# Two banks for the gate broadcasts and three weighted buffers in the last stage of a fused transformer kernel

**Profiler page.** How to read it: one execution, slowest core, us unless ns; L and a number is a source line. 1 busy time by engine, 2 the same in 40 slices (tenths; PEclk the granted TensorE clock), 3 DMA queues, 4 the chain that set the end, 5 groups by cost and what they waited for, 6 DMA issues and landing times. The chain is left out here.

```text
span 565.3 us, 8466 instructions; the slowest of 8 cores (558.1 to 565.3 us)
## 1 busy us (share of the span) xinstructions
PE 447.3 (79%) x3064; PEld 250.4 (44%) x3064; DVE 334.3 (59%) x670; ACT 275.6 (49%) x708; POOL 133.1 (24%) x103
## 2 busy tenths in 40 slices
PE   1478989761899889989997987378978878689885
PEld 1134434320566556656575765224534433224223
DVE  1434774741787999889888997721545432642341
ACT  1313323320799889968987874044422314342430
POOL 0093070310130137415720282230010010000000
PEclk9978999995699999999999999559667556899997
DMA  8940000196059019602910000000000000000001
GB/s 231 332 141 0 1 2 0 33 151 67 1 120 133 2 44 141 72 1 80 158 17 2 1 3 1 0 2 0 2 0 0 1 0 0 1 1 1 0 0 29
DMA packets 22297, 25.04 MB, mean 44 GB/s; under 512 B 3184, under 2 KB 21616, under 8 KB 21744
## 3 DMA queue, kind: packets, MB, share of 16 engines
q1 hardware_dynamic: 22256, 24.50, 22.3%
HBM read 19.38 MB, written 5.11 MB: 43 GB/s over the span
## 5 line engine op out<-in xcount | busy, mean ns | idle before, releaser
L971 ACT ACTIVATE a_e<-a_s,a_nmx 128x384 f32<-128x384 f32 x192 | 111.5, 595 | 15.3 <-DVE a_nmx L1053 14.9
L1053 DVE TENSOR_REDUCE a_nmx<-a_s 128x2 f32<-128x768 f32 x96 | 91.2, 951 | 10.7 <-PE a_s L840 10.2
L850 PE MATMUL a_t<-w,a_e 128*128 128x128 f32 x576 | 86.5, 282 | 8.5 <-DVE a_dt L1081 7.0
L850 PEld LDWEIGHTS a_t<-w,a_e 128*128 128x128 f32 x576 | 68.1, 144 | 29.4 <-DVE a_dt L1081 11.6
L1719 DVE TENSOR_TENSOR k_gw<-k_gl,k_w 128x768 f32<-128x768 f32 x32 | 30.5, 954 | 48.7 <-PE k_a L1475 38.4
L1664 ACT ACTIVATE k_gl<-k_l 128x768 f32<-128x768 f32 x36 | 29.1, 811 | 50.5 <-PE k_l L1581 50.5
L1081 DVE COPY a_dt<-a_t 128x384 f32<-128x384 f32 x96 | 51.8, 540 | 0.5 <-PE a_t L850 0.3
L979 ACT COPY a_dt<-a_t 128x384 f32<-128x384 f32 x96 | 47.6, 496 | 7.4 <-PE a_t L850 7.3
L840 PE MATMUL a_s<-n_ke,n_qe 96*128 96x384 bf16 x96 | 25.5, 351 | 21.3 <-SPq L764 16.4
L971 ACT ACTIVATION_READ_ACCUMULATOR a_e<-a_s,a_nmx 128x1 f32 x192 | 41.7, 217 | 0.0
L1581 PE MATMUL k_l<-k_hTr,w 64*128 64x384 f32 x144 | 39.6, 610 | 1.6 <-ACT k_r1wTf L1619 1.6
(11 more groups left out here) (367 smaller groups left out, 784.8 us busy)
## 6 DMA issues: line engine op xcount, KB each, us to landing
n_scratch<-n_parts SPq DMA_DIRECT2D x16, 288.0 KB, 3.5
w<-pack_dram SPq DMA_DIRECT2D x1, 3920.0 KB, 32.2
n_qe<-n_scratch SPq DMA_DIRECT2D x12, 192.0 KB, 7.1
n_ke<-n_scratch SPq DMA_DIRECT2D x12, 192.0 KB, 9.2
a_qe<-n_scratch SPq DMA_DIRECT2D x12, 192.0 KB, 6.0
a_ke<-n_scratch SPq DMA_DIRECT2D x12, 192.0 KB, 7.6
x_r<-x_dram SPq DMA_DIRECT2D x1, 2048.0 KB, 12.3
t_x<-x_dram SPq DMA_DIRECT2D x1, 2048.0 KB, 22.1
```

The lines of the kernel that those rows point to most:

```text
L850: mm = pe.transpose(t_ps[m][:, 128 * j:128 * j + 128], E[u % 3][:, m, 128 * j:128 * j + 128], W("ident"))
L971: a = act.activation(E[u % 3][:, m, :], s_ps[u % 2][:, m, 0:L], ACT.Exp, bias=nmx[:, u % 4, m:m + 1], accum_out=Z[k][:, u, m:m + 1])
L1053: v.tensor_reduce(nmx[:, u % 4, :], s_ps[u % 2][:, :, 0:L], AX_X, ALU.max, negate=True).then_inc(s["mx"], 1)
```

**Starting point.**

- median of 3 runs: 568.46 us (567.54 to 569.87)
- the profiled execution's own time: 567.03 us
- span of its slowest core (core 1): 565.3 us; cores 558.1 to 565.3
- TensorE matmul busy: 447.3 us, 79%
- VectorE busy: 334.3 us, 59%
- ScalarE busy: 275.6 us, 49%
- `gw` product, line 1719: 32 times, 954 ns each; 48.7 us idle before it

**Computes.**

```python
def _L0_ffn_ref(x, ...):        # first expert layer: 4 experts, top 2, and a shared MLP
    h = relu(relu(x @ eW1 + eb1) @ eW2 + eb2);  all_out = h @ eW3 + eb3
    gates = softmax(x @ gW + gb); topv, topi = top_k(gates, 2); topw = softmax(topv)
    return shared(x) + sum(take(all_out, topi) * topw)

def _L1_attn_ref(x, ...):       # BATCH = 1, 64 groups of one channel each
    y = group_norm(...)         # one channel a group: its result is the bias alone
    return (y * silu(x @ wg)) @ wo + bias

def _L1_ffn_ref(x, ...):        # second expert layer: 8 experts of width 256, top 2, and a shared one
    shared = gelu(x @ W1s + b1s) @ W2s + b2s
    rw = softmax(x @ Wr); topw, topi = top_k(rw, 2); topw = topw / sum(topw)
    mask = one_hot(topi) * topw, summed
    h = gelu(einsum('bsd,edf->bsef', x, W1p) + b1p)
    return shared + einsum('bsed,bse->bsd', h @ W2p + b2p, mask)

h = h + _L0_ffn_ref(_layernorm(h), ...)
h = h + _L1_attn_ref(_layernorm(h), ...)
h = h + _L1_ffn_ref(_layernorm(h), ...)
```

**Modification.** The routing logits move from their own bank into the bank of the token-major outputs (`o_ps`), and a count of both kinds of use makes TensorE wait until the previous user has been read. The bank that comes free becomes a second `w_ps`; broadcasts alternate between the two, and each waits for the broadcast two before it rather than one. `gw` has three buffers rather than two, indexed by a count over all experts and images. The order of the steps, and each instruction's shape, stay as they are.

```diff
+    BOTH_AT = bank_users(ORDER, {"r0_logits": 1, "r1_logits": 1, "f_out": 1, "g_out": 1, "x_out": 1})
...
-        gw = [sb(f"gw{k}", [128, 2, L]) for k in range(2)]
+        gw = [sb(f"gw{k}", [128, 2, L]) for k in range(3)]
...
-        t_ps = ps("t", [128, 512])
-        w_ps, a_ps, o_ps = ps("w", [128, 512]), ps("a", [128, 512]), ps("o", [128, 512])
+        w_ps = [ps(f"w{k}", [128, 512]) for k in range(2)]
+        a_ps, o_ps = ps("a", [128, 512]), ps("o", [128, 512])
-        logits_ps = t_ps[:, 0:PT * E1].rearrange("p (a b) -> p a b", b=E1)
+        logits_ps = o_ps[:, 0:PT * E1].rearrange("p (a b) -> p a b", b=E1)
...
-                    src = gw[e % 2] if e < E1 else gl[(NE * n + e) % 3]
+                    src = gw[(E1 * n + e) % 3] if e < E1 else gl[(NE * n + e) % 3]
...
+                def token_bank(step, n):
+                    before = [use for use, at in BOTH_AT.items() if at < BOTH_AT[step, n, 0]]
+                    wait_for(pe, s["h"], len([use for use in before if use in O_AT]))
+                    wait_for(pe, s["t_used"], len([use for use in before if use in T_AT]))
...
# the first product of to_tokens and of g_out
-                    wait_for(pe, s["h"], O_AT[step, n, 0])
+                    token_bank(step, n)
...
# the logits
-                        wait_for(pe, s["t_used"], T_AT[step, n, 0])
+                        token_bank(step, n)
...
# the expert steps on TensorE (f_l3 and g_gate in the same way)
                         if e < E1:
-                            wait_for(pe, s["w_used"], W_AT[step, n, 0])
-                            pe.matmul(w_ps[:, 0:L], pick1[:, 128 * e:128 * e + 128], wTb["r1"][:, n], start=True, stop=True)\
+                            at = W_AT[step, n, 0]
+                            wait_for(pe, s["w_used"], at - 1)
+                            pe.matmul(w_ps[at % 2][:, 0:L], pick1[:, 128 * e:128 * e + 128], wTb["r1"][:, n], start=True, stop=True)\
                                 .then_inc(s["w_ps"], 1)
...
# the products on VectorE
-                        if tile >= 2:
-                            m, f = divmod(tile - 2, E1)
+                        if tile >= 3:
+                            m, f = divmod(tile - 3, E1)
                             v.wait_ge(s["x_l2"], NE * m + f + 1)
-                        v.tensor_tensor(gw[e % 2][:, :, :], gl[(NE * n + e) % 3][:, :, :],
-                                        w_ps[:, 0:L].unsqueeze(1).broadcast_to([128, 2, L]), ALU.mult).then_inc(s["w_used"], 1)
+                        v.tensor_tensor(gw[tile % 3][:, :, :], gl[(NE * n + e) % 3][:, :, :],
+                                        w_ps[W_AT[step, n, 0] % 2][:, 0:L].unsqueeze(1).broadcast_to([128, 2, L]), ALU.mult).then_inc(s["w_used"], 1)
```

More of the change, by code:

```diff
@@ L1546, in _ @@
                         for q in range(2):
-                            wait_for(pe, s["w_used"], W_AT[step, n, q])
-                            pe.matmul(w_ps[:, 0:L], pick0[:, 128 * q:128 * q + 128], wTb["r0"][:, n], start=True, stop=True)\
+                            at = W_AT[step, n, q]
+                            wait_for(pe, s["w_used"], at - 1)
+                            pe.matmul(w_ps[at % 2][:, 0:L], pick0[:, 128 * q:128 * q + 128], wTb["r0"][:, n], start=True, stop=True)\
                                 .then_inc(s["w_ps"], 1)
@@ L1564, in _ @@
                         for i in range(PER):
-                            wait_for(pe, s["w_used"], W_AT[step, n, i])
-                            pe.matmul(w_ps[:, 0:L], W("glg", 0, 128, rows=64), hT["g"][0:64, PER * n + i], start=True, stop=True).then_inc(s["w_ps"], 1)
+                            at = W_AT[step, n, i]
+                            wait_for(pe, s["w_used"], at - 1)
+                            pe.matmul(w_ps[at % 2][:, 0:L], W("glg", 0, 128, rows=64), hT["g"][0:64, PER * n + i], start=True, stop=True).then_inc(s["w_ps"], 1)
                     if step == "g_out":
                         pe.wait_ge(s["w_used"], W_AT["g_gate", n, PER - 1] + 1)
-                        wait_for(pe, s["h"], O_AT[step, n, 0])
+                        token_bank(step, n)
                         for j in range(PT):
@@ L1651, in _ @@
                             act.wait_ge(s["w_ps"], W_AT[step, n, i] + 1)
-                            act.activation(th[:, PER * n + i], w_ps[0:64, 0:L], ACT.Tanh, scale=0.5).then_inc(s["th"], 1)
+                            act.activation(th[:, PER * n + i], w_ps[W_AT[step, n, i] % 2][0:64, 0:L], ACT.Tanh, scale=0.5).then_inc(s["th"], 1)
                     if step in GELU:
@@ L1700, in _ @@
                                 v.wait_ge(s["l_ps"], L_AT[step, n - 2, 0] + 1)
-                            v.tensor_tensor(h2w[n % 2][:, q], h2[n % 2][:, q], w_ps[:, 0:L], ALU.mult).then_inc(s["w_used"], 1)
+                            v.tensor_tensor(h2w[n % 2][:, q], h2[n % 2][:, q], w_ps[W_AT[step, n, q] % 2][:, 0:L], ALU.mult).then_inc(s["w_used"], 1)
                     if step == "g_gate":
@@ L1704, in _ @@
                             v.wait_ge(s["sg"], i + 1)
-                            v.scalar_tensor_tensor(y[0:64, i], w_ps[0:64, 0:L], halfb[:, :], sg[:, i], ALU.mult, ALU.mult)\
+                            v.scalar_tensor_tensor(y[0:64, i], w_ps[W_AT[step, n, i - PER * n] % 2][0:64, 0:L], halfb[:, :], sg[:, i], ALU.mult, ALU.mult)\
                                 .then_inc(s["w_used"], 1)
```

**Estimate beforehand.** The prediction took a TensorE-VectorE handshake to bound the expert steps, closing at 2.28 us. Gains of 9.5 + 3 + 1 less 1 make 12.5 us off 568.5, so 556.0 us, between 550 and 562.5.

**Effect.** Change in run time: -2.7%.

| | before | after |
|---|---|---|
| median of 4 runs | 569.16 us (567.54 to 570.60) | 554.38 us (551.48 to 554.81) |
| profiled execution's own time | 567.03 us | 554.81 us |
| span of the slowest core | 565.3 us (core 1) | 552.9 us (core 4) |

The ratio is 0.973, 95% interval 0.9686 to 0.9774. The cores' spans now lie between 540.5 and 552.9 us.

The account below looks back on a forecast made before the run.

Parts of the forecast that it names:

- The loop: Expert steps: TensorE's broadcast waits for VectorE's copy, 0.43 us true stall; a 2.28 us step would take 1.85.
- Slack on both edges of the loop: Expert steps: two banks and three weighted buffers give both edges a step of slack, so TensorE sets the pace.
- 22 regular steps, 9.5 us: Expert steps: about 22 of the 32 weighted steps run in the stalled pattern, 22 x 0.43 = 9.5 us gained.
- One broadcast behind other VectorE work, 1 us: One broadcast waited 3.6 us for a copy standing behind other VectorE work; 1 us of it returns.
- The gate stage, 3 us: Gate stage: its second broadcast waited 3.3 us for the first tile's product; two such waits give 3 us together.
- Sharing the bank costs at most 1 us: Shared bank: an output waits for VectorE to read the routing logits, costing 1 us at most.
- The clock is the doubt: TensorE's clock, 0.50 from 460 to 470 us: a dip that moves or grows gives or takes several us.
- the forecast's way to a slower end: Around the second pair's routing, two half-clock stretches, 8 us longer each, outweigh the gain, for 572 us; slower: chance 0.03.

**Why the prediction was right, and where its reasons were not.**

The forecast was 556.0 us, from 550 to 562.5; the measured time is 554.38 us beside 569.16 before, ratio 0.973 (0.9686 to 0.9774). The main cause is the second PSUM bank of the gate broadcasts, the small matmuls that TensorE writes into `w_ps`: with it and only two weighted buffers the kernel took 551.7 us, with three buffers and one bank 569.5 us. With two banks TensorE hardly waits any more for VectorE to read the last broadcast: of the 12.9 us that went between the first and the last broadcast of the second expert layer on the slowest profiled cores, 11.4 were its idle time (15.5 to 4.1 us), and 1.4 came from the clock.

The sum landed near the measured time partly by luck: one of its large terms was too large and a small one too small. Below, `x3:0` is the broadcast of expert 3 of the second expert layer for image 0 of a core's four images.

- **The loop.** The forecast said that in a regular expert step TensorE's broadcast waits for VectorE's product, 0.43 us of true stall, so that a step of 2.28 us would take 1.85. It takes 1.91 us, with TensorE never waiting. The mechanism held; the stall was 0.37 us, as 0.55 us rather than 0.5 of the idle time of the weight loads is there without any stall.
- **Slack on both edges of the loop.** The forecast gave the gain to the second bank and the third weighted buffer together. The buffer wasn't needed. With the second bank alone a step takes 1.91 us. The second layer needs a product that was begun a step earlier, so VectorE may wait for its buffer (27.3 us in all in that run) at no cost that shows. With the third buffer alone a step takes 1.91 to 1.97 us as well, since the product may begin at the GELU's end; there the gain is confined to the regular steps, and the kernel took 569.5 us. Either cut opens the regular loop, and only the bank opens the rest.
- **22 regular steps, 9.5 us.** This term was mis-sized. About 12 steps had the full pattern, 12 x 0.37 = 4.4 us. Together with the less regular ones, where the stall was longer (`x0` to `x1` of images 2 and 3: 1.97 to 1.11 us each), the steps of images 1 to 3 that got shorter gave 6.9 us. Two steps at half clock took 2.8 us of it back, so 4.1 us were left. Seen by engine, the idle time of TensorE there fell from 5.5 us to nothing.
- **One broadcast behind other VectorE work, 1 us.** Too small, and by luck this made up for the term above. In image 0 VectorE's normalization and routing stand between two products. A broadcast that waits for the product waits for them as well; with two banks TensorE goes one step ahead. The four steps from `x3:0` to `x7:0` took 17.2 us before and 11.9 after, 5.2 us less, partly as stalls are gone (one of 1.6 us among them) and partly as the clock returned to its full level some 10 us earlier. Over image 0, up to the second broadcast of image 1, the idle time fell from 10.0 to 4.1 us and the clock gave 3.0 us. With the old wait in all expert steps the kernel took 562.3 us, 7.9 more than the changed one. With the old wait in image 0 alone it took 555.7 us, 1.3 more and within the spread of the runs: part of those stalls is absorbed by VectorE's routing chain, which sets the end of image 0's stretch either way. What decides when the clock returns stays open: with the same old waits in image 0 it came back 20 us after the first broadcast on some cores and 27 on others.
- **The gate stage, 3 us.** TensorE's two waits there were 2.1 us each before and are gone, 4.2 us rather than 3. But the changed kernel with the gate's wait put back took 554.2 us (ratio 0.9683 to 0.9794 of the kernel before): the 4.2 us were lost where the waits stand, and the stretches at half clock behind them were shorter. So with the other waits gone no part of the measured gain can be put down to the gate, to within some 3 us of noise.
- **Sharing the bank costs at most 1 us.** Right: with the shared bank alone one output waits 0.65 us longer, and the kernel took 571.5 us beside 570.6, ratio 1.0006 (0.9984 to 1.0029). The Trainium skill ("PSUM — Partial Sum Buffer", "PSUM bank collisions raise a hardware error") asks for semaphores by bank and quadrant, or simply by bank, rather than by address. The kernel's guard of the shared bank by one count of both uses keeps to that, and its price here is the 0.65 us.
- **The clock is the doubt.** Right in kind: it moved parts by 1 to 4 us either way, and not by the 16 us of the forecast's way to a slower end. The same changed kernel had 87.9 us between its first and last broadcast on one core and 92.5 on another.

What stays open is how the 14.8 us divide between the places of the change. Put back one at a time, the parts don't add up: 0.0 us for the gate's wait, 1.3 for the wait in image 0, 7.9 for the wait in all expert steps. The half-clock stretches moved in each of these runs. With all expert steps waiting again the kernel was still 8.7 us faster than the kernel before, with three weighted buffers, the gate stage and the first expert layer as changed; what each of these gives there was not measured. The first expert layer's use of the second bank was never put back alone; on the two profiled cores a pair of its broadcasts, with the matmuls that use them, took 2.14 us rather than 2.65 and 2.47 rather than 2.75 at full clock.

**What to carry to other kernels.**

When a loop of two engines closes over two buffers, ask which of them the bound engine itself waits for: a large idle time in the profile (VectorE's 38.4 us for the second layer, before its product) belonged to an engine that was not the bound one, and freeing it alone gave 1.1 us, hardly clear of noise. A bank that two short uses can share buys a second bank for a handshake that runs 32 times; it took more idle time out of image 0, where the reading engine has long other work in its order (5.9 us), than out of the three images behind it (5.5 us). Don't add up the gains of several removed waits before measuring them together: here the half-clock stretches moved with every one, by 1 to 4 us either way.

**What the runs showed of the hardware.**

- The granted clock of TensorE fell without any gap in its work: 1.00 up to the output matmuls with 64 columns, then 0.66 at 506 to 510 us and 0.50 at 510 to 514, with the matmul side busy 4.00 of 4.00 us (and the weight loads 3.21). The kernel before fell behind the same output and for a shorter time (0.80 and 0.77 in the windows 518 to 522 and 522 to 526 us). By the Trainium skill ("TensorE: Matmul & The Clock Gate", "HAM oscillation — how this bites in real kernels"), gaps in TensorE's work bring the half rate: the 3.2 us wait at 478 us, with 0.50 behind it, agrees; the fall at 507 us, without a gap in the records, doesn't. Nor does a wait of the same length always bring it: with the gate's wait put back, core 4 waited 3.19 us at the same place and stayed at 1.00 in all windows from 474 to 486 us.
- A kernel with more waiting can be as fast as one with less. With a stall of 2.1 us put back into each of the two gate stages, images 1 to 3 took 52.2 us rather than 56.1 on six of eight cores, at a higher clock. That the earlier wait is the reason isn't shown: with two banks and two weighted buffers, and no stall put back, one core had 52.2 us as well.
- One kernel's cores differ in when the clock returns. In the changed kernel the stretch from the first to the last broadcast took 87.9 to 92.5 us in one execution.
- A releaser on the weight-load side can be no stall at all: at full clock 0.55 us stood ahead of the broadcasts whether the row named a product or "issue", with no idle time on the matmul side.
